# Sixteen-head graph attention on one core: the sum of a head's two weighted halves moves from VectorE to GpSimd

**Trace summary.** One profiled execution on the slowest core, in us unless ns is written; L12 is line 12 of the kernel. 1 busy time (PEld: TensorE's weight loads), 2 busy tenths in 40 slices (PEclk: granted clock), 3 DMA queues, 4 the chain that ended last, 5 costly groups with the idle time before them and its releaser, 6 DMA issues.

```text
span 1042.7 us, 30632 instructions
## 1 busy us (share of the span) xinstructions
PE 1012.7 (97%) x13096; PEld 865.5 (83%) x13096; DVE 858.5 (82%) x1247; ACT 810.3 (78%) x674; POOL 3.0 (0%) x8
## 2 busy tenths in 40 slices
PE   7999999999999999999999989999999999999997
PEld 2469999999999999995554469999999999998543
DVE  4698999999999999996886258888778887777686
ACT  1399999999999999971453389988888888892551
POOL 0000000000000000000000000000000000000000
PEclk9999999999999999999999999999999999999999
DMA  8961111111111111105311111000100000001412
GB/s 352 397 225 44 43 43 43 44 43 43 43 43 43 43 43 43 43 12 150 114 68 54 44 62 42 22 22 22 35 29 23 21 22 36 28 2 43 121 51 111
DMA packets 21268, 70.60 MB, mean 68 GB/s; under 512 B 2864, under 2 KB 3760, under 8 KB 16656
## 3 DMA queue, kind: packets, MB, share of 16 engines
q1 hardware_dynamic: 20432, 67.19, 17.8%
q10 hardware_dynamic: 704, 1.48, 0.4%
HBM read 60.07 MB, written 8.59 MB: 66 GB/s over the span
## 4 chain that ended last, share of the span: by engine, by line
PE 69%; DVE 12%; issue 9%; DMA 5%; ACT 3%; SPq 0%; DVEq 0%; ACTq 0%
PE psum L1137 50%; PE psum L1098 8%; DVE num L797 3%; DMA arena<-x 3%; PE psum L1282 3%; ACT arena L481 2%; PE psum L1216 2%; PE psum L1259 2%; PE psum L1178 1%; DVE arena L736 1%; DVE num L832 1%; DVE arena L786 1%; DVE w_proj L786 1%; DVE arena L753 1%; PE psum L1128 1%
## 5 line engine op out<-in xcount | busy, mean ns | idle before, releaser
L1137 PE MATMUL psum<-arena 128*128 128x100 bf16 (+1 forms) x9472 | 694.2, 224 | 7.7 <-DVE arena L786 3.8
L481 ACT ACTIVATE arena<-arena,thr 128x1024 uint8<-128x1024 f32 (+2 forms) x480 | 684.3, 1513 | 8.0 <-DMA arena<-rows 5.4
L1137 PEld LDWEIGHTS psum<-arena 128*128 128x128 fp8e4 x9472 | 641.0, 96 | 11.9 <-issue 10.3
L769 DVE SCALAR_TENSOR_TENSOR arena<-arena,near 128x512 uint32<-128x512 uint32 (+1 forms) x192 | 234.0, 1219 | 41.4 <-ACT arena L481 41.4
L1137 PE MATMUL psum<-arena,w_proj 128*128 128x100 bf16 x1792 | 172.0, 206 | 0.0
L797 DVE TENSOR_REDUCE num<-psum 128x264 f32<-128x792 f32 (+1 forms) x128 | 120.5, 971 | 32.6 <-PE psum L1137 30.3
L1137 PEld LDWEIGHTS psum<-arena,w_proj 128*128 128x128 fp8e4 x1792 | 125.7, 95 | 0.0
L1098 PE MATMUL psum<-w_proj,feat 128*128 128x512 f32 x256 | 115.4, 606 | 7.4 <-DMA w_proj<-w_seq 7.2
L1098 PEld LDWEIGHTS psum<-w_proj,feat 128*128 128x128 f32 x256 | 48.8, 194 | 67.2 <-issue 58.2
L786 DVE TENSOR_SCALAR arena<-arena 128x512 uint32<-128x512 uint32 (+1 forms) x184 | 92.4, 503 | 13.9 <-PE psum L1137 7.8
L1128 PE MATMUL psum<-arena 128*128 128x200 bf16 x512 | 83.8, 251 | 3.6 <-DVE num L797 3.3
(11 more groups left out here) (84 smaller groups left out, 577.4 us busy)
## 6 DMA issues: line engine op xcount, KB each, us to landing
arena<-adjT SPq DMA_DIRECT2D x16, 1024.0 KB, 9.4
arena<-rows SPq DMA_DIRECT2D x15, 1024.0 KB, 4.7
arena<-rows SPq DMA_DIRECT2D x16, 512.0 KB, 3.7
arena<-x SPq DMA_DIRECT2D x16, 256.0 KB, 2.8
x_keep<-arena SPq DMA_DIRECT2D x16, 256.0 KB, 2.1
arena<-x_keep SPq DMA_DIRECT2D x16, 256.0 KB, 2.7
out<-arena SPq DMA_DIRECT2D x16, 256.0 KB, 2.1
feat<-xT SPq DMA_DIRECT2D x3, 1024.0 KB, 13.6
```

The lines of the kernel that those rows point to most:

```text
L481: nc.scalar.activation(firsts(lay, t).bitcast(u8)[:, part], row(lay, s % 2)[:, part], ACT.Identity, bias=thrv(lay)[:, lay.head(q, s), 0, t ...
L769: nc.vector.scalar_tensor_tensor(out=tiles, in0=tiles, scalar=SIGNS, in1=near_tiles(lay, s, t).bitcast(u32), op0=ALU.bitwise_xor, op1=ALU. ...
L1137: last = nc.tensor.matmul(bank_out(lay, it, m, m + 1), tiles[m][:, at], src[:, m, :], start=(first and i == 0), stop=(t == T - 1), skip_gr ...
```

**Timings so far.**

| what | value |
|---|---|
| time of the profiled execution | 1044.51 us |
| its span in the trace | 1042.7 us |
| TensorE matmul (PE) busy | 1012.7 us, 97% |
| VectorE (DVE) busy | 858.5 us, 82% |
| ScalarE (ACT) busy | 810.3 us, 78% |
| GpSimd (POOL) busy | 3.0 us, 8 instructions |
| mean granted TensorE clock | 0.999 of full speed |

**Computes.**

```python
# first layer
seq = (x @ W_seq).reshape(N, H, DH)                     # N 2048, H 16, DH 32
score1 = jnp.einsum('nhd,d->hn', seq, a1)
score2 = jnp.einsum('nhd,d->hn', seq, a2)
scores = leaky_relu(score1[:, :, None] + score2[:, None, :], negative_slope=0.2)
scores = scores + (1.0 - adj)[None, :, :] * MASK_VAL
attn = softmax(scores, axis=-1)
hidden = jnp.einsum('hij,jhd->ihd', attn, seq).reshape(N, D_IN)
x = layernorm(x + elu(hidden @ W_out + b_out))
# second layer: the same attention with 8 heads on x, elu, then
# relu(enc @ W1.T + b1), relu(. @ W2.T + b2), relu(. @ W3.T + b3), . @ W4.T + b4
x = layernorm(x + ...)
```

**Change tried.** For heads 0 to 14 of the first layer, step 5 of the normalisation (the sum of the two halves into `feat`) leaves VectorE's program and becomes one GpSimd instruction a head, which waits until step 4 of that head is done (the fifth count of `norm_order`). VectorE's first bank sum of the next head waits until that add has read `num`. Head 15 keeps its two adds on VectorE. TensorE waits for both before it transposes.

```diff
+        def halves(lay):
+            size = lay.NI * lay.C
+            return num[:, 0:2 * size].rearrange("p (t m c) -> p t m c", t=lay.NI, m=2)
...
 # GpSimd's program
                 nc.gpsimd.partition_all_reduce(bmax[:, 0:lay.H], bmax_part[:, 0:lay.H], P, RMAX)\
                     .then_inc(S[lay.name, "bmax_made"], 1)
+                if lay is L0:
+                    for u in range(UNITS - 1):
+                        pool.wait_ge(S["l0", "norm_order"], 5 * (u + 1))
+                        nc.gpsimd.tensor_tensor(feat[:, :, u * L0.DH:(u + 1) * L0.DH],
+                                                halves(L0)[:, :, 0, 0:L0.DH], halves(L0)[:, :, 1, 0:L0.DH],
+                                                ALU.add).then_inc(pool_hid_made, 1)
...
 # VectorE's program
                 def drain_banks(q, s, b):
 
+                    if lay is L0 and b == 0 and SB * q + s >= 1:
+                        dve.wait_ge(pool_hid_made, SB * q + s)
                     dve.wait_ge(S[n, "acc_ready"], SB * BANKS * q + (BANKS * s + b + 2))
...
-                            if not first and p in NORM_AT:
+                            if not first and p in NORM_AT and not (lay is L0 and NORM_AT[p] == 5):
                                 normalise(*before, NORM_AT[p])
...
 # TensorE's program
-                        pe.wait_ge(S["l0", "hid_made"], UNITS + (t + 1) // (T // 2))
+                        pe.wait_ge(pool_hid_made, UNITS - 1)
+                        pe.wait_ge(S["l0", "hid_made"], 1 + (t + 1) // (T // 2))
```

More of the change, by code:

```diff
@@ L231, in gat_kernel @@
         shift_made = sem("shift_made")
+        pool_hid_made = sem("pool_hid_made")
         act_out_made = sem("act_out_made")
```

**Effect.** Change in run time: +0.25%.

| kernel | median us | range us | runs |
|---|---|---|---|
| before | 1043.72 | 1043.26 to 1045.03 | 8 |
| after | 1046.40 | 1045.81 to 1048.16 | 8 |

The ratio after to before is 1.0025, with a 95% interval of 1.0016 to 1.0034: the change costs 2.7 us, and the time lies above the stated range.

A forecast was written before the change was run, and what follows sets the result against it. The prediction took ScalarE's pace, about 25.86 us a unit, to set the first layer's end; VectorE's removed adds lay off that path, so the terms summed to zero in the units: 1043.6 us, range 1042.2 to 1045.6.

The forecast's parts named there:

- the semaphores: First layer's units: the added semaphore waits cost well under 0.1 us a unit.
- three times: GpSimd's add, first layer: even at three times 683 ns it is done within some 12 us, before `num` is needed.
- ScalarE sets the end of the layer: First layer: ScalarE's pace is 25.86 us a unit; VectorE eats up its lead, then waits from about 344 us.
- the change takes 0.6 us a unit from VectorE: First layer: 15 adds of 683 ns leave VectorE, 10.2 us as recorded, about 0.6 us a unit net of overlap.
- GpSimd may cost VectorE up to 1.0 us a unit: First layer's units: GpSimd reading SBUF beside VectorE has room of 1.0 us a unit, so nothing is added.
- The way to the other side: First layer: GpSimd's add holds VectorE 1.3 us or more a head, up to 4 us, 1047.5 us; slower: chance 0.14.
- the second layer is untouched: Second layer: the change does not touch it.

**Why the prediction was wrong.**

The prediction was that the time would not change: 1043.6 us, within 0.2%. It became 1046.4 us, 2.7 us slower (ratio 1.0025, 1.0016 to 1.0034).

**The main cause.** GpSimd's add and VectorE's mask instructions do not run at the same time. The add is issued while VectorE runs mask and value instructions back to back, is held off (5.45 us recorded), and when it gets in, VectorE's next mask instruction stands still: 1.36 us in place of 0.68, once a head. That 0.68 us, with a gap of 0.24 us that the moved add had covered, is more than the 0.61 us that the move saves. VectorE's unit (the work of one head) grows from 25.46 to 25.77 us, and over the 15 heads VectorE no longer makes up the distance by which it starts behind ScalarE. With the add alone left out and all waits kept, the kernel took 1043.71 us and no mask was prolonged; so the add is the cause, not the semaphores. With an add of the same size, read by nobody, put beside the kernel before at the same point, it took 1057.38 us; with that add started at the bank sums, which read PSUM, 1044.11 us. The kernel before took 1043.87 us beside these runs. The add's result was not waited for: it was done 6.2 us before the next bank sum (264.60 against 270.84), although it took eight times VectorE's 683 ns where the prediction had allowed three times.

The Trainium skill's page "SBUF — State Buffer", section "Who interferes with whom", says that GpSimd shares one pair of SBUF ports with VectorE, as an exclusive lock held for a whole instruction, against VectorE instructions with two SBUF inputs or in a two-port mode, and that `tensor_reduce` never contends on trn2. The runs agree as far as they go. Beside the masks one instruction a head is prolonged (1.36 us for 0.68). The add, of a size that took 1.28 us beside the bank sums, is not done within the 2.28 us of a first-mask instruction with two SBUF inputs (261.35 to 263.63). Beside the `TENSOR_REDUCE` bank sums, which here read PSUM, nothing is prolonged (1.28 us for the add). The rule alone does not say why the add was passed over at three boundaries between VectorE's instructions before it got in; that stays open. That the ports are the reason is the page's account; the runs show only that the two take turns.

**That ScalarE sets the end of the layer in the kernel before: right.** The steps were that ScalarE's pace is 25.86 us a unit, that it starts with a lead, and that VectorE, at 25.46 us a unit, eats it up by 344 us. With VectorE relieved by 0.36 us a unit the time stayed at 1043.71 us, and the unit became 25.86 us as soon as VectorE had caught up; with 256 columns a unit taken from ScalarE's compares as well, and given to VectorE, the kernel took 1040.88 us.

**That the change takes 0.6 us a unit from VectorE: too much.** It took away 0.61 us of adding, but the add had stood between the first masks and the second masks that read them, and had covered a gap of 0.24 us there. Net it was 0.36 us: VectorE's own unit went from 25.46 to 25.10 us, seen in the kernel without GpSimd's add.

**That GpSimd may cost VectorE up to 1.0 us a unit and nothing comes of it: the step that failed.** The cost was 0.68 us a unit, well within the room given, and the kernel was slower. The room had been worked out as the distance between two paces (0.6 + 0.4 us). But VectorE starts the layer some 4 us behind ScalarE, since ten units of 25.46 us were needed to close the distance at 0.4 us a unit. It has 15 units to do that in, so by this estimate it must be at least 0.27 us a unit quicker than ScalarE, and the room above its old pace was only about 0.13 us. The ledger of VectorE's unit is 25.46 - 0.61 + 0.24 + 0.68 = 25.77 us, which is also what the trace shows. It is 0.09 us quicker than ScalarE, wins 1.4 us back in 15 units, and stays some 2.5 us behind.

The distance can be read in the traces, from the end of ScalarE's last compare of a head to the start of VectorE's last first-mask instruction of that head. The second and the fifteenth head in the kernel after (start us, us):

```profile
96.55 3.88 ACT L492 ACTIVATE arena<-arena,thr 128x2048 uint8<-128x2048 f32 x2
...
106.77 2.28 DVE L780 SCALAR_TENSOR_TENSOR arena<-arena,near 128x2048 uint32<-128x2048 uint32 x1
...
432.83 3.88 ACT L492 ACTIVATE arena<-arena,thr 128x2048 uint8<-128x2048 f32 x2
...
441.73 2.29 DVE L780 SCALAR_TENSOR_TENSOR arena<-arena,near 128x2048 uint32<-128x2048 uint32 x1
```

It is 6.34 us in the second head (100.43 to 106.77) and still 5.02 us in the fifteenth (436.71 to 441.73). In the kernel before it is 6.34 us in the second head too, but falls by 0.41 us a unit to 2.13 us in the thirteenth and stays there: 4.2 us are made up. In the sixteenth head VectorE has no values of a next head to build, so the distance is shorter there. That head in the kernel before:

```profile
438.00 25.97 ACT L481 ACTIVATE arena<-arena,thr 128x2048 uint8<-128x2048 f32 x14
...
464.18 2.28 DVE L769 SCALAR_TENSOR_TENSOR arena<-arena,near 128x2048 uint32<-128x2048 uint32 x1
```

The same in the kernel after:

```profile
438.51 24.07 ACT L492 ACTIVATE arena<-arena,thr 128x2048 uint8<-128x2048 f32 x13
...
465.12 2.28 DVE L780 SCALAR_TENSOR_TENSOR arena<-arena,near 128x2048 uint32<-128x2048 uint32 x1
```

Before, VectorE starts 0.21 us after ScalarE's last compare (463.97 to 464.18), after the change 2.54 us (462.58 to 465.12). The other way round the sum is 15 times 0.31 us, 4.65 us, less what VectorE spent waiting for ScalarE in the last five units before, 1.9 us (idle 0.19, 0.32, 0.32, 0.32 and 0.37 us, each with the 0.08 us more by which successive records overlap): 2.75 us, against 2.7 measured.

**The way to the other side was the right one with a wrong threshold.** The prediction named, as the strongest way to a slower kernel, GpSimd's add holding VectorE up, but asked for 1.3 us a head before it would show, again because it set VectorE's pace against ScalarE's pace and took the lead as used up. With the starting distance counted, anything over about 0.5 us a head (0.36 + 0.13, an estimate) shows.

**That the second layer is untouched: right as far as the traces go.** From TensorE's first transpose behind the units to the end it is 566.0 us in both traces (476.7 to 1042.7 and 478.0 to 1044.0), and the first layer's units alone differ by the 2.7 us of the medians.

**What to carry to other kernels.**

Before handing an add to GpSimd, look at what VectorE runs in that stretch: beside the masks and the instructions with two SBUF inputs of this kernel GpSimd did not run in parallel, it took turns, and cost VectorE 0.68 to 1.03 us for an add that VectorE does in 0.61; beside bank sums out of PSUM it was free. If an engine starts a stage behind another one and is quicker (VectorE behind ScalarE here), its room is not the difference of the two paces but that difference less the starting distance divided by the number of rounds. And before an instruction is taken out of a row, see whether it covers the wait between its two neighbours; here that gave back 0.24 of 0.61 us.

**What was not expected of the hardware.**

- The recorded length of GpSimd's instruction says how long it was held off, not what it costs: the same add was recorded with 1.28 us beside the bank sums, 5.45 us in the kernel after, and 10.81 us where VectorE left no gap, while VectorE lost 0, 0.68 and 1.03 us.
- GpSimd did not get in at the first boundary between two VectorE instructions. By where a VectorE instruction is prolonged, it was passed over at three boundaries in the kernel after and at eight in the kernel with the second add, and got in behind a first-mask instruction in both. That place alone is not enough: with the second add one of the eight, at 270.03 us, lies behind a first-mask instruction too, ahead of VectorE's own add. Which boundaries let it in was not tried and stays open.
- In both traces in which VectorE lost time, its instruction began on time and then stood (1.36 and 2.31 us recorded), so VectorE's loss shows as a longer instruction and not as idle time. VectorE's busy time of 25.59 us in a unit of 25.77 holds some 0.68 us of standing.
